# Second attention: counts behind turned probabilities, queries ahead of keys, combine's maxima subtracted in two halves

**Profiler page.** How to read it: one execution, slowest core, us unless ns; L and a number is a source line. 1 busy time by engine, 2 the same in 40 slices (tenths; PEclk the granted TensorE clock), 3 DMA queues, 4 the chain that set the end, 5 groups by cost and what they waited for, 6 DMA issues and landing times.

```text
span 1354.5 us, 29297 instructions
## 1 busy us (share of the span) xinstructions
PE 1284.6 (95%) x8693; PEld 1143.4 (84%) x8693; DVE 980.5 (72%) x3049; ACT 949.2 (70%) x2393; POOL 281.5 (21%) x317
## 2 busy tenths in 40 slices
PE   8789999999999999999999999799999999979997
PEld 6678888887899889998999988788888888858886
DVE  7988888556777777777777775488888988832331
ACT  2478888888766666666666665388888888835552
POOL 5331110000111111111111110122233233221335
PEclk9899999999999999999999999899999999989999
DMA  7134444446666666666666666555555556315542
GB/s 204 46 132 161 163 167 157 157 183 242 187 198 198 190 204 188 204 193 194 197 190 206 190 196 188 177 152 149 159 164 151 156 151 179 100 37 142 131 98 23
DMA packets 180178, 220.16 MB, mean 163 GB/s; under 512 B 23572, under 2 KB 147002, under 8 KB 180080
## 3 DMA queue, kind: packets, MB, share of 16 engines
q1 hardware_dynamic: 146912, 178.81, 43.2%
q10 hardware_dynamic: 25488, 33.19, 7.4%
q0 software_dynamic: 7680, 6.95, 2.7%
HBM read 141.51 MB, written 79.90 MB: 163 GB/s over the span
## 4 chain that ended last, share of the span: by engine, by line
PE 58%; DVE 7%; ACT 5%; issue 3%; DMA 1%; POOL 1%; POOLq 0%; SPq 0%; DVEq 0%; ACTq 0%
PE bank L115 23%; PE bank L1361 22%; ACT probs L1899 4%; PE bank L1844 3%; PE bank L91 2%; DVE head_neg_max L2136 2%; PE bank L1809 2%; PE bank L1801 2%; PE bank L1752 1%; PE bank L94 1%; DVE slot_logits L1954 1%; PE bank L1819 1%; DVE qk_padded L2090 1%; PE bank L1832 1%; DVE ln_stats L2075 0%
## 5 line engine op out<-in xcount | busy, mean ns | idle before, releaser
L1361 PE MATMUL bank<-e_w,e_h_full 128*128 128x192 f32 x1920 | 324.9, 326 | 0.4
L1361 PEld LDWEIGHTS bank<-e_w,e_h_full 128*128 128x128 f32 x1920 | 310.6, 190 | 1.7 <-ACT e_h_full L1442 1.3
L1442 ACT ACTIVATE e_h_full<-bank,e_b 128x512 f32<-128x512 f32 x240 | 164.9, 688 | 156.0 <-PE bank L115 156.0
L1297 POOL TENSOR_TENSOR e_ln_rstd<-e_ln_var_eps,minus_half 128x4 f32<-128x4 f32 x62 | 62.4, 1007 | 437.0 <-DVE e_ln_var_eps L1493 437.0
L1899 ACT ACTIVATE probs<-bank,head_neg_max 128x128 f32<-128x128 f32 x384 | 134.5, 390 | 8.4 <-DVE head_neg_max L2136 6.9
L1500 DVE TENSOR_SCALAR e_rows<-e_slot_sums,e_ln_mean_var,e_ln_rstd 128x192 f32<-128x192 f32 x248 | 77.5, 375 | 77.5 <-POOL e_ln_rstd L1297 77.5
L1403 ACT ACTIVATE e_x_full<-bank,e_ln_shift,e_ln_gain 128x512 f32<-128x512 f32 x124 | 76.4, 666 | 40.6 <-issue 36.5
L1110 PE MATMUL bank<-x,dispatch_weights 128*128 128x193 f32 x512 | 95.9, 329 | 5.5 <-ACT slot_stage L955 4.7
L115 PE MATMUL bank<-e_x_hi,e_w1hi 128*128 128x512 f32 x216 | 95.0, 440 | 4.2 <-DVE e_x_hi_over_lo L109 1.8
L1752 PE MATMUL bank<-slot_outputs_then_w_part,combineT 128*128 128x193 f32 x512 | 94.3, 337 | 2.4 <-ACT combineT L1877 1.5
L1752 PEld LDWEIGHTS bank<-slot_outputs_then_w_part,combineT 128*128 128x128 f32 x512 | 84.8, 192 | 8.8 <-issue 7.4
(11 more groups left out here) (295 smaller groups left out, 3062.4 us busy)
## 6 DMA issues: line engine op xcount, KB each, us to landing
slot_sums<-slot_stage SPq DMA_DIRECT2D x64, 386.0 KB, 3.2
e_slot_sums<-slot_sums SPq DMA_DIRECT2D x64, 386.0 KB, 3.6
slot_outputs<-e_stage ACTq DMA_DIRECT2D x64, 384.0 KB, 3.7
slot_outputs_then_w_part<-slot_outputs SPq DMA_DIRECT2D x30, 768.0 KB, 4.9
e_w<-in_w SPq DMA_DIRECT2D x64, 288.0 KB, 2.9
slot_logits<-kept_logits SPq DMA_DIRECT2D x32, 512.0 KB
slot_logits<-slot_logits SPq DMA_DIRECT2D x32, 512.0 KB, 3.9
e_w1raw<-in_w SPq DMA_DIRECT2D x80, 192.0 KB, 2.7
```

What stands on the lines that cost most here:

```text
L1297: pool.tensor_tensor(rs[u][:], ve[u][:], half[:], ALU.pow).then_inc(rstd_ready, 1)
L1361: last = pe.matmul(y, hf[:, k, js], w2s[u][:, k, :], start=k == 0, stop=k == MT - 1)
L1442: act.activation(hf[:, m, :], hbank(u, m), act_fn, bias=b1s[:, m, ds(n, 1)]).then_inc(acted, 1)
```

**Timings so far.**

- time, median of 3 runs: 1355.14 us (1353.74 to 1356.28)
- profiled execution: 1356.25 us, span 1354.5 us
- TensorE matmul busy (PE): 1284.6 us, 95% of the span
- TensorE weight load busy (PEld): 1143.4 us, 84%
- VectorE busy (DVE): 980.5 us, 72%
- ScalarE busy (ACT): 949.2 us, 70%
- from 1000 to 1020 us, inside the stage: PE 19.16, PEld 17.11, DVE 17.62, ACT 17.48 us busy of 20.00 us
- granted TensorE clock from 1000 to 1020 us: 1.00
- combine's maxima subtracted, L1954, one of 128x1024: 1.21 us

**Computes.**

```python
# end of the first layer: combine, softmax over all 1024 slots of a token
C = jax.nn.softmax(logits.reshape(bsz, m, n * p), axis=-1)
Y = jnp.einsum('bsd,bms->bmd', Ys, C)
h = h + Y
# second attention, on layernorm(h), residual added
qkv = x @ w_qkv.T
q, k, v = jnp.split(qkv, 3, axis=-1)
q = _rope(q * scale)
k = _rope(k)
attn = jax.nn.softmax(jnp.einsum('bhid,bhjd->bhij', q, k), axis=-1)
out = jnp.einsum('bhij,bhjd->bhid', attn, v)
out = out @ w_proj.T + b_proj
# ahead of the second layer's experts: choice of expert, place in its list
expert_index = jnp.argmax(router_probs, axis=-1)
position_in_expert = (jnp.cumsum(expert_mask, axis=0) * expert_mask)
```

**Modification.** TensorE's counts (turns with z) now stand behind the turning of the probabilities instead of ahead of it. Queries (k = 0) are turned ahead of keys (k = 1), and the wait for `h3_ready` stands ahead of the keys alone. From turn 2 on, VectorE's subtraction of the combine's maxima is done in two instructions of 128x512: the first where the whole one was, the second behind the routing's steps, right ahead of the split of x4T.

```diff
--- before.py
+++ after.py
@@ -1785,6 +1785,13 @@
                         pe.wait_ge(S["o_ready"], p + 1)
                         matmuls(pe, projected, [(oT[:, g * P:(g + 1) * P], Wp[:, g, :]) for g in range(2)]
                                 ).then_inc(S["p_done"], 1)
+                    if a is not None:
+                        for k in range(3):
+                            pe.wait_ge(S["S_exp"], 4 * a + 2 + k)
+                            for m in range(4):
+                                s, g = divmod(k * 4 + m, 3)
+                                last = pe.transpose(bank[:, 4 + k, m * P:(m + 1) * P], pr[:, s, g, :], ident[:])
+                            last.then_inc(S["pT_done"], 1)
                     if z is not None:
                         pe.wait_ge(S["S_exp"], 4 * (NB if a is None else a + 1))
                         past(pe, S["counts_read"], z)
@@ -1793,18 +1800,11 @@
                         pe.wait_ge(S["chosen"], z + 1)
                         matmuls(pe, bank[:, 7, 0:P], [(upto[:], onehot_wide[:]), (ones[:], so_far_wide[:])]
                                 ).then_inc(S["counted"], 1)
-                    if a is not None:
-                        for k in range(3):
-                            pe.wait_ge(S["S_exp"], 4 * a + 2 + k)
-                            for m in range(4):
-                                s, g = divmod(k * 4 + m, 3)
-                                last = pe.transpose(bank[:, 4 + k, m * P:(m + 1) * P], pr[:, s, g, :], ident[:])
-                            last.then_inc(S["pT_done"], 1)
                     if q is not None:
                         pe.wait_ge(S["rope_ready"], q + 1)
-
-                        past(pe, S["h3_ready"], q - 1)
-                        for k in (1, 0):
+                        for k in (0, 1):
+                            if k == 1:
+                                past(pe, S["h3_ready"], q - 1)
                             for g in range(3):
                                 last = pe.transpose(
                                     bank[:, 2 - k, g * P:(g + 1) * P],
@@ -1949,10 +1949,13 @@
             def _(dve):
                 st = Steps(dve, steps)
 
-                def less_max(b):
+                def less_max(b, chunks=slice(0, NC)):
                     dve.wait_ge(lg_in[b % 2], 32 * (b // 2 + 1))
-                    dve.tensor_tensor(lg[b % 2][:], lg[b % 2][:], nmb[b % 2][:].unsqueeze(1)
-                                      .broadcast_to([P, NC, P]), ALU.add).then_inc(S["C_ready"], 1)
+                    part = lg[b % 2][:, chunks, :]
+                    last = dve.tensor_tensor(part, part, nmb[b % 2][:].unsqueeze(1)
+                                             .broadcast_to([P, chunks.stop - chunks.start, P]), ALU.add)
+                    if chunks.stop == NC:
+                        last.then_inc(S["C_ready"], 1)
 
                 def read_logits(r):
 
@@ -2039,8 +2042,10 @@
                     if z is not None:
                         dve.wait_ge(steps, choice)
                         choice = st.mark(dve.tensor_reduce(first[:], ranked[:], AX_X, ALU.max))
-                    if n is not None:
+                    if n is not None and t < 2:
                         less_max(n)
+                    if n is not None and t >= 2:
+                        less_max(n, slice(0, NC // 2))
                     if w is not None:
                         st.wait()
                         dve.tensor_copy(to_i[w % 3][:], row_f[:]).then_inc(S["placed"], 1)
@@ -2122,6 +2127,8 @@
                         read_counts(z)
                     if r is not None:
                         read_logits(r)
+                    if n is not None and t >= 2:
+                        less_max(n, slice(NC // 2, NC))
                     if y is not None:
                         dve.wait_ge(S["x4_hi_ready"], y + 1)
                         past(dve, S["v_done"], y)
```

**Predicted.** It took a loop between TensorE and VectorE in the second attention to set the turn. Gains of 0.07 and 0.33 us sum to 0.40 us a pair; about 15 pairs give 6 us, so 1349 us, range 1339 to 1353.5.

**Outcome.** The edit hardly moved the run time (-0.47%).

The changed kernel takes 1348.8 us (median of 8 runs, 1347.94 to 1350.61) against 1355.2 us before (8 runs, 1352.02 to 1356.53). The ratio is 0.9953, 95% interval 0.9944 to 0.9962: 6.4 us less, between 5.1 and 7.6 us.

The account below looks back on a forecast made before the run.

Parts of the forecast that it names:

- The step that a loop sets the turn: Second attention: a TensorE-VectorE loop sets the turn; TensorE waits 0.28 us each turn for normalised rows, delivered some 3.3 us later.
- queries turned ahead of keys bring nothing: TensorE's turning of queries: starts some tenths earlier, but TensorE only waits longer for the normalised rows; nothing counted.
- The step that the gain of a turn is not the 0.6 us moved: Rotary product on VectorE: can't start before the projection ends, so 0.07 us without counts and 0.33 us with.
- The step that the half fits into the 0.84 us: VectorE ahead of the split of x4T: idles 0.84 us for ScalarE, so the moved half, about 0.6 us, fits.
- The slower end that I named: Second half delays the split, the combine's exponentials and head maxima 0.1 us in each of 32 turns: 1358 us; slower 0.06.
- The step that without moving the counts the turn with counts stays bound by TensorE: Turns with counts: moving counts removes TensorE's 0.57 us probabilities wait, so normalised rows bind again; not added to 0.33 us.
- The step that about 15 full pairs give 6 us: Second attention's turns: 0.40 us saved per pair of turns, about 15 full pairs, 6 us in all.
- The fast end: Pairs of turns: if the loop binds less than read, up to 1.2 us each, or 18 us.

Follow-up runs that it names:

- the kernel with one chunk: Changed kernel, but from turn 2 only the last of eight chunks of the combine's logits has its maxima subtracted, late; 1349.33 us, ratio 0.9962 to before.

**Why the prediction was right in the cause, and where it missed.**

The prediction was 1349 us (1339 to 1353.5) and 1348.8 us was measured. The main cause is the half of the subtraction that left its place ahead of the rotary product: with the halves alone, TensorE's order as before, the kernel took 1349.31 us, and with TensorE's order alone 1355.62 us against 1355.4 us before. Whether the whole subtraction, moved behind the rotary product, would have done as well was not tried.

- **The step that a loop sets the turn: projection, rotary product, normalised rows, next projection.** Right. With TensorE's new order alone, TensorE, 95% busy, lost its 0.57 us wait for the probabilities in every second turn, and the turns stayed at 10.28 and 9.99 us (10.26 and 9.99 before): what it saved it waited longer for the normalised rows. That queries turned ahead of keys bring nothing was right as well: with keys first again, 12 pairs of turns took 238.60 us in place of 238.59 us. The Trainium skill, "Perfetto Trace Analysis", section "Optimization Strategy", says to find the gaps of the engine in question and make what they wait for start sooner. The runs agree for the normalised rows, whose earlier start shortened the turn, and not for the wait for the probabilities: removing that one, in TensorE's new order, was worth nothing (ratio 1.0005).
- **The step that the gain of a turn is not the 0.6 us moved but what lies between the end of the projection and the rotary product: 0.07 us without counts, 0.33 us with.** Right. The delays fell from 0.10 to 0.04 us and from 0.36 to 0.03 us, and 12 pairs of turns went from 243.37 to 238.59 us, 0.40 us a pair. With seven eighths of the subtraction left out altogether the pairs took 238.46 us: the projection is the floor.
- **The step that the half fits into the 0.84 us in which VectorE waits for ScalarE ahead of the split of x4T.** Right: the idle time there is now 0.24 us. The slower end that I named, the split held up by 0.1 us in each turn, did not come.
- **The step that without moving the counts the turn with counts stays bound by TensorE.** Right in kind, but much smaller than it reads: with the halves alone the wait of 0.57 us is there, and the distance that begins in a turn with counts stays at 9.99 us in place of 9.92 us. By their sums the 12 pairs lose 0.55 us. In time it doesn't stand out (1349.31 and 1348.8 us).
- **The step that about 15 full pairs give 6 us.** This is the step that missed. Only 12 pairs between the sixth and the thirtieth rotary product have the two distances; the first five distances together lost 0.33 us and the last two 0.19 us. The term is 4.8 us and not 6 us, and from the first to the last rotary product the stage went from 312.46 to 308.20 us, 4.3 us.
- **The fast end: up to 1.2 us a pair, if the loop binds less, 18 us in all.** That sum gives 1337 us, below the range's own end of 1339 us; no kernel here came near either.

That the median fell by 6.4 us, close to the 6 us forecast, is in part luck: some 2 us of it go with the granted TensorE clock, a term that the prediction does not have. The median clock was 0.985 in 18 runs of the kernel before and 0.99 in the 8 runs after, and at equal clock a straight line through the runs of all six kernels gives a gain of 4.5 us (an estimate), 4.3 us for the halves alone and nothing for TensorE's order alone. The profiled executions, of 1354.5 and 1347.3 us, show the same split: 4.3 us of their difference lie between the first and the last rotary product, 1.3 us ahead of them, where the change does not yet act, and 1.7 us behind. The mean granted clock behind the last rotary product was 0.94 before and 0.96 after, and in the first 80 us 0.94 and 0.98.

Whether moving the work itself raises the clock stays open. The four kernels in which at most half of the subtraction stands ahead of the rotary product, 25 runs, show a mean clock of 0.988 and the two with the whole of it there, 30 runs, 0.985, but in the profiled executions a part of the difference lies where the change does not act, in the first 80 us. A single execution can mislead here: the profiled one with TensorE's order alone took 1351.99 us, the fastest of its 12, at a clock of 0.989, though its stage was as long as before (313.14 and 312.46 us).

**What to carry to other kernels.**

A busy engine can stand in a loop with another one: look at the wait that comes after the one to be removed, because the time may only move there, as it did here. For the gain of an earlier start, find what else that start waits for, and count the distance to it, not the work that was moved. Work that isn't urgent can go in front of a wait that the engine has in any case, and the number of turns that have the pattern is to be counted in the trace, not taken from the length of the loop. Where the granted clock differs between runs, compare runs of equal clock, or the stage itself in the traces, before a gain of a few us is put down to a change.

**What the runs showed of the hardware.**

Splitting an instruction on VectorE has a price that can be read here. The subtraction's two forms in after, and its form in the kernel with one chunk (min, median and max of the duration in ns, first and last start):

```profile
L1955 DVE TENSOR_TENSOR slot_logits<-slot_logits,token_neg_max_rows x60: 670/680/1222, 853.1 to 1161.4; 128x512 f32<-128x512 f32 x58, 128x1024 f32<-128x1024 f32 x2
```

```profile
L1955 DVE TENSOR_TENSOR slot_logits<-slot_logits,token_neg_max_rows x31: 278/284/1219, 853.0 to 1159.9; 128x128 f32<-128x128 f32 x29, 128x1024 f32<-128x1024 f32 x2
```

For each partition, 128, 512 and 1024 elements take 284, 680 and about 1220 ns: some 1.03 to 1.06 ns for each element and about 0.15 us for each instruction. Two halves cost 1.36 us in place of 1.21 us, and the 0.15 us more lies where VectorE would have idled. The Trainium skill, "VectorE: DVE Perf Modes", section "The TRN2 errata — SBUF-src ops pay a fixed extra latency per instruction", has (N + 151) / 0.96 ns for an addition of two tensors in fp32, measured at 512 and 2048 elements. Worked out by it, and so an estimate for 128 and 1024 elements, the three sizes take 291, 691 and 1224 ns, and the trace agrees within 2.5%.
